# Second feed-forward's down projection as two 64-row tiles of TensorE, one expert of a pair per PSUM bank

**Trace summary.** How to read it: one execution, slowest core, us unless ns; L and a number is a source line. 1 busy time by engine, 2 the same in 40 slices (tenths; PEclk the granted TensorE clock), 3 DMA queues, 4 the chain that set the end, 5 groups by cost and what they waited for, 6 DMA issues and landing times.

```text
span 3182.7 us, 59018 instructions
## 1 busy us (share of the span) xinstructions
PE 2928.6 (92%) x18304; PEld 2197.7 (69%) x18304; DVE 2068.4 (65%) x5093; ACT 1655.9 (52%) x4105; POOL 950.4 (30%) x997
## 2 busy tenths in 40 slices
PE   5989999999999999989999999999999999899897
PEld 3677676766757667676776867668576776767666
DVE  3656666666766666666666666667666666666566
ACT  4427365373744727456274653737447274563635
POOL 4333132331423323233332323324233232332202
PEclk9989999999999999999999999999999999999899
DMA  3230020301203020030300203011030200302000
GB/s 121 73 84 1 25 71 7 88 7 34 55 7 88 8 63 27 9 87 7 85 5 20 75 7 88 7 43 46 7 88 8 71 19 10 85 7 81 7 4 4
DMA packets 146267, 129.96 MB, mean 41 GB/s; under 512 B 11568, under 2 KB 113776, under 8 KB 145520
## 3 DMA queue, kind: packets, MB, share of 16 engines
q1 hardware_dynamic: 145904, 125.47, 14.1%
HBM read 120.19 MB, written 5.24 MB: 39 GB/s over the span
## 4 chain that ended last, share of the span: by engine, by line
PE 48%; issue 22%; POOL 11%; DVE 7%; DMA 6%; ACT 4%; SPq 2%; POOLq 0%; DVEq 0%; ACTq 0%
PE PD L1336 8%; PE PA L1327 8%; PE PD L1328 8%; POOL er L569 6%; DMA er<-scratch 5%; PE PM L1089 4%; POOL er L557 3%; DVE x L1045 2%; PE PA L1107 2%; PE PD L1370 2%; PE PM L1190 2%; POOL rst L498 2%; PE PA L1111 1%; PE PA L1148 1%; PE PD L1107 1%
## 5 line engine op out<-in xcount | busy, mean ns | idle before, releaser
L663 ACT ACTIVATE er<-er,nmx 128x120 f32<-128x120 f32 x1024 | 390.0, 383 | 37.0 <-DVE nmx L884 36.8
L569 POOL TENSOR_TENSOR er<-er,rrc 128x480 f32<-128x480 f32 x256 | 251.2, 986 | 519.7 <-DVE rrc L901 519.7
L641 ACT ACTIVATE er<-er 120x512 f32<-120x512 f32 x256 | 156.7, 627 | 446.1 <-POOL er L557 418.6
L557 POOL TENSOR_TENSOR er<-er,zk 120x512 f32<-120x512 f32 x256 | 263.1, 1046 | 352.4 <-DMA er<-scratch 351.1
L1204 PE MATMUL PD<-qT,kz 128*120 128x128 f32 x2048 | 281.6, 295 | 72.1 <-DVE x L1045 36.4
L688 ACT ACTIVATE oT<-PA 128x512 f32<-128x512 f32 x288 | 170.0, 597 | 331.7 <-PE PA L1327 324.4
L536 POOL TENSOR_TENSOR v_sb<-v_sb,rkh 120x1024 f32<-120x1024 f32 x64 | 122.7, 1919 | 692.9 <-PE PA L1148 683.5
L1204 PEld LDWEIGHTS PD<-qT,kz 128*120 128x120 f32 x2048 | 255.5, 197 | 100.9 <-DVE pT_hid L847 45.2
L985 DVE TENSOR_TENSOR pT_hid<-PD,oT 128x512 f32<-128x512 f32 x288 | 194.2, 688 | 182.4 <-PE PD L1328 133.8
L1327 PE MATMUL PA<-er,w0g_sb 128*128 128x512 f32 x576 | 308.8, 619 | 0.8 <-ACT oT L688 0.8
L847 DVE SCALAR_TENSOR_TENSOR pT_hid<-er,PD 120x512 f32<-120x512 f32 x256 | 174.1, 686 | 206.6 <-ACT er L641 139.9
(11 more groups left out here) (223 smaller groups left out, 5962.3 us busy)
## 6 DMA issues: line engine op xcount, KB each, us to landing
er<-scratch SPq DMA_DIRECT2D x256, 240.0 KB, 3.9
ab<-scratch SPq DMA_DIRECT2D x256, 128.0 KB, 3.3
x_in<-x SPq DMA_DIRECT2D x16, 256.0 KB, 3.9
out<-x SPq DMA_DIRECT2D x16, 256.0 KB, 3.7
c_in<-ctx_in SPq DMA_DIRECT2D x16, 240.0 KB, 4.6
c_raw<-ctx_in SPq DMA_DIRECT2D x16, 240.0 KB, 3.1
mask_in<-mask SPq DMA_DIRECT2D x16, 240.0 KB, 3.3
w0g_sb<-w0g SPq DMA_DIRECT2D x1, 1152.0 KB, 6.0
```

The source lines that it names most:

```text
L557: pool.tensor_tensor(blk, blk, zk[:, n * HB:(n + 1) * HB].unsqueeze(2).broadcast_to([SC, HB, S]), ALU.add).then_inc(zadd, 1)
L569: pool.tensor_tensor(blk, blk, rrc[:, n % RING, :].unsqueeze(2).broadcast_to([128, HB, SC]), ALU.mult).then_inc(pnorm, 1)
L663: last = nc.scalar.activation(row, row, ACT.Exp, bias=nmx[:, n % RING, i:i + 1], scale=DH ** -0.5, accum_out=rsm[:, n % RING, i:i + 1])
```

**Timings so far.**

- median of 3 runs: 3185.11 us (3183.29 to 3196.13)
- the profiled execution's own span: 3182.7 us
- TensorE (PE) busy: 2928.6 us, 92%
- VectorE (DVE) busy: 2068.4 us, 65%
- ScalarE (ACT) busy: 1655.9 us, 52%
- GpSimd (POOL) busy: 950.4 us, 30%
- TensorE in the chain that ended last: 48%

**Computes.**

```python
g = jnp.einsum('nh,ehi->eni', x, Wg)
u = jnp.einsum('nh,ehi->eni', x, Wu)
y = jnp.einsum('eni,eih->enh', jax.nn.silu(g) * u, Wd)
routed = jnp.einsum('enh,ne->nh', y, cw)
out = routed + _mlp(x, Wg_s, Wu_s, Wd_s)
...
x = x + jnp.tanh(g_ffn[1]) * out
```

**Change tried.** The down projection of a pair was, for each sequence, one matmul over all 128 rows of `hid` against weights of 256 columns in which each expert's 128 columns are zero in the other's rows. It becomes two matmuls of 64 rows against 128 columns, on rows 0 to 63 and 64 to 127, the first expert's outputs for all four sequences in one PSUM bank and the second's in another. VectorE adds expert by expert, four adds for each, instead of two sequences at a time, and the semaphore `added` goes. The loads of the weights change only in their layout.

```diff
-        w1d_sb = sb("w1d_sb", [128, U1, 2, D])
+        w1d_sb = sb("w1d_sb", [128, U1, D])
...
                     if u >= 2:
-                        for part in range(2):
-
-                            dve.wait_ge(d_done, at("d_done", y1_job(u - 2, part if u > 2 else 0) + 1))
-                            y = bank(at, y1_job(u - 1, part)).rearrange("p (b e d) -> p b e d", b=2, e=2)
-                            for r in range(2):
-                                e = 2 * (u - 2) + r
-                                for b in range(2):
-                                    tile = x3[:, 2 * part + b, :]
-                                    step = nc.vector.scalar_tensor_tensor(tile, y[:, b, r, :], cw1[:, 2 * part + b, e:e + 1],
-                                                                          tile, ALU.mult, ALU.add)
-                                    last = r == 1 and b == 1
-                                    step.then_inc(d_done if last else added, 1)
-                                if r == 0:
-                                    dve.wait_ge(added, at("added", 3 * (2 * (u - 2) + part) + 2))
+                        for r in range(2):
+                            e = 2 * (u - 2) + r
+                            earlier = y1_job(u - 1) if r else y1_job(u - 2, min(u - 2, 1))
+                            dve.wait_ge(d_done, at("d_done", earlier + 1))
+                            y = bank(at, y1_job(u - 1, r)).rearrange("p (b d) -> p b d", b=NB)
+                            for b in range(NB):
+                                add = nc.vector.scalar_tensor_tensor(x3[:, b, :], y[:, b, :], cw1[:, b, e:e + 1],
+                                                                     x3[:, b, :], ALU.mult, ALU.add)
+                            add.then_inc(d_done, 1)
...
                     if u >= 2:
-                        for part in range(2):
-                            dst = d_bank(at, y1_job(u - 1, part), u1_job(u - 1) + 1)
-                            for i in range(2):
-                                b = 2 * part + i
-                                last = pe.matmul(dst[:, i * 256:(i + 1) * 256], hid[:, (u - 1) % 2, 0, b * S:(b + 1) * S],
-                                                 w1d_sb[:, u - 2, :, :].rearrange("p r d -> p (r d)"), start=True, stop=True)
-                            last.then_inc(d_full, 1)
+                        first = d_bank(at, y1_job(u - 1, 0), u1_job(u - 1) + 1)
+                        second = d_bank(at, y1_job(u - 1, 1), u1_job(u - 1) + 1)
+                        for b in range(NB):
+                            rows = hid[:, (u - 1) % 2, 0, b * S:(b + 1) * S]
+                            cols = slice(b * D, (b + 1) * D)
+                            up = pe.matmul(first[:, cols], rows[0:64], w1d_sb[0:64, u - 2, :], start=True, stop=True)
+                            low = pe.matmul(second[:, cols], rows[64:128], w1d_sb[64:128, u - 2, :], start=True, stop=True)
+                        up.then_inc(d_full, 1)
+                        low.then_inc(d_full, 1)
```

More of the change, by code:

```diff
@@ L58 @@
     "R1": {"lo": 1, "gate1": 1, "route1": 20},
-    "F1": {"out": 16, "added": 3 * 2 * (U1 - 1)},
+    "F1": {"out": 16},
 }
@@ L362, in flamingo_kernel @@
         route, gate_ready, route1, gate1_ready = sem("route"), sem("gate_ready"), sem("route1"), sem("gate1_ready")
-        added = sem("added")
         out_written = sem("out_written")
@@ L425, in s_l0a @@
                     for p in range(2):
-                        sp.dma_start(w1d_sb[64 * p:64 * p + 64, 0:U1 - 1, p, :], w1d[p]).then_inc(w_ffn1, 16)
-                    sp.dma_start(w1d_sb[0:64, U1 - 1, 0, :], w1ds).then_inc(w_ffn1, 16)
+                        sp.dma_start(w1d_sb[64 * p:64 * p + 64, 0:U1 - 1, :], w1d[p]).then_inc(w_ffn1, 16)
+                    sp.dma_start(w1d_sb[0:64, U1 - 1, :], w1ds).then_inc(w_ffn1, 16)
             def s_q(g, at):
@@ L1362, in t_f1 @@
                             last = pe.matmul(dst[:, b * D:(b + 1) * D], hid[0:64, 0, 0, b * S:(b + 1) * S],
-                                             w1d_sb[0:64, U1 - 1, 0, :], start=True, stop=True)
+                                             w1d_sb[0:64, U1 - 1, :], start=True, stop=True)
                         last.then_inc(d_full, 1)
                     if u >= 2:
-                        for part in range(2):
-                            dst = d_bank(at, y1_job(u - 1, part), u1_job(u - 1) + 1)
-                            for i in range(2):
-                                b = 2 * part + i
-                                last = pe.matmul(dst[:, i * 256:(i + 1) * 256], hid[:, (u - 1) % 2, 0, b * S:(b + 1) * S],
-                                                 w1d_sb[:, u - 2, :, :].rearrange("p r d -> p (r d)"), start=True, stop=True)
-                            last.then_inc(d_full, 1)
+                        first = d_bank(at, y1_job(u - 1, 0), u1_job(u - 1) + 1)
[7 more added lines that the diff above has]
+                        low.then_inc(d_full, 1)
             run_stages(pe, {"L0A": t_l0a, "KT": t_kt, "F0K": t_f0, "Q": t_q, "L0B": t_l0b, "L1": t_l1, "R1": t_r1, "F0": t_f0, "F1": t_f1})
```

**Forecast.** The prediction took nearly always busy VectorE to bound the second feed-forward: 1.3 + 0.15 - 0.5 = 0.95 us a stage, times 16: 15 us, plus perhaps a little for turning to half tiles, giving 3203 us; range 3192 to 3250.

**After the run.** The kernel now needs 0.89% more time.

The changed kernel is slower: 3219.05 us in the median of 4 runs (3206.82 to 3228.5), against 3189.61 us of the kernel before in the runs taken with it, a ratio of 1.0089 (95% interval 1.006 to 1.0119). The profiled execution is the slowest of the first four, and that of the kernel before (3182.7 us) stands at the fast end of its runs, so the 44.1 us between the two spans overstate the loss.

What follows compares the result with a forecast made beforehand.

Steps and rivals of the forecast that it cites:

- The new stall: Second feed-forward, second and third pairs: all 16 matmul instructions behind the eighth add, VectorE stalls 0.65 us, twice per stage.
- The half tiles overlap: Down projection matmuls: row tiles overlap like column tiles, 16 instructions in 1.1 us; if not, 2.3 us and some 3250 us.
- The saved waits: VectorE's adds in the second feed-forward: waiting half as often saves about 0.015 us each, 0.5 us over 32.
- The fourth pair: Second feed-forward, last pair: its second bank comes free halfway, after four adds, costing about 0.15 us.
- The sum: Per stage of the second feed-forward: 1.3 + 0.15 - 0.5 = 0.95 us, times 16: 15 us.
- TensorE's clock: Risk in the second feed-forward and the scores behind it: longer TensorE pauses may lower its clock; no size given.
- the turn to half tiles and back: TensorE turning from whole array to half tiles and back in the second feed-forward: may add a little, no separate size.
- The way to the end: End of the second feed-forward: next group's scores start 0.5 us after the last add, so VectorE delay should reach the end.
- The other side: Strongest way to end not slower: shorter matmuls hide under other work, only saved waits count, 3177 us; faster 0.05.

**Why the kernel got slower, and where the prediction was right and wrong.**

The main cause is that TensorE waits for both PSUM banks of a pair of experts before the pair's first matmul. The second bank comes free only after the eighth add of the preceding pair, so VectorE, which had been busy without a break, idles 0.65 us ahead of the second and again ahead of the third pair's adds, in 13 of the loop's 14 trips (in the other, at a lower clock of TensorE, 1.51 and 0.61 us). The kernel before with nothing but this order of waits, whole-array matmuls and all, lost as much: 1.0077 (1.005 to 1.0104) of the kernel before, against 1.0076 and 1.0089 for the full change. With the half tiles kept, but the second bank waited for only behind the first expert's matmuls, it was 1.0016 (0.9998 to 1.0035). One pass through the second feed-forward is called a stage here.

- The new stall. The prediction put all of a pair's matmuls behind the eighth add, covered by the gating product alone, and gave 0.65 us for the second and the third pair. The mechanism was right. The idle times are 0.65 and 0.65 us; counted as the prediction counted, from the start of the product to the start of the next adds, 1.33 and 1.34 us stand against 0.59 and 0.63 before, so the stalls are 0.74 and 0.71 us, together 0.15 more than forecast.
- The half tiles overlap. The prediction took 1.1 us for 16 instructions, from the column tiles of another stage. They took 1.16 us (from 387.35 to 388.51), and 1.71 us when the second half was issued behind the first: two tiles' instructions start within 0.01 us of each other, and the pairs are 0.11 us apart. The Trainium skill says under TensorEngine Tiling (Array Packing), Key Properties, that different tiles can run weight loads and matmuls in parallel; the trace agrees, with those numbers. That speed was of no use here: TensorE only pauses longer, 1.44 us, until VectorE has emptied the banks. The Trainium skill warns on the same page, under PSUM Bottleneck: "Tiling speeds up TensorE but not PSUM evacuation". The adds that empty the banks took 2.37 us for eight after and 2.41 before, so the trace agrees.
- The saved waits: this step failed. The prediction held that waiting after every fourth add, not every second, saves 0.015 us an add, 0.5 us a stage. Eight adds took 2.37 us against 2.41, so some 0.04 us for each of two sets of eight. In the trace's start times, before, only the two waits for `added` in eight adds held an add back, to 0.38 us from the one ahead of it where 0.26 is usual, and the turn to the other half of the sequences was free. After, there is one held add in eight, but it comes 0.46 us after the one ahead of it; two waits stand in front of it now, for the other expert's last add and then for the bank, and no run tells which of them adds the time. Two times 0.12 went and 0.20 came.
- The fourth pair: forecast 0.15 us, measured 0.13 (16 adds in 4.87 us, before 4.74). That the numbers agree is luck: at the full clock VectorE does not wait for TensorE ahead of this pair. Among its adds and the third pair's three are held 0.20 us each where four were held 0.12 us each, which makes 0.12 of the 0.13.
- The sum. Forecast 0.95 us a stage and 15 us; measured at the full clock 17.27 - 15.77 = 1.5 us (1.45 of the two stalls and 0.13, less 0.09 of saved waits), times 16: 24 us. (The two stages behind the loop grew by 2.1 and 0.7 us.) What lacks to the 26 to 29 us between the medians fits TensorE's clock, which the prediction named only as a risk: in five trips of the profiled execution stages of 18 us and more, 4.8 us in all, and slower scores behind them. With extra matmuls put into TensorE's pauses, no stage of the loop was longer than 17.28 us, and the ratio, 1.0083 (1.0058 to 1.0107), was the same within its interval, so this part is small and not told apart from the scatter of the runs. The few us that the prediction added for the turn to half tiles and back no run prices alone.
- The way to the end. The prediction read the scores of the next group as held back by the last add. In a trip with a slow stage they start 0.56 us before the last add ends, so they do not wait for it. In all 13 trips that go round the loop they start 2.3 to 3.5 us after TensorE's own last matmul of the stage began, in both kernels. In the last trip, which does not go round, they start 0.39 us after it in the kernel before and 0.45 us in the changed one, more than 2 us ahead of the end of the last add. The delay arrives all the same, because those last matmuls themselves stand behind the adds. What TensorE does in that time, at the turn of the loop, stays open and was not tried. The fourth pair's adds and the scores in the trip with the slow stage:

```profile
1380.36 2.37 DVE L1042 SCALAR_TENSOR_TENSOR x<-PD,cw,x 128x128 f32<-128x128 f32 x8 [0.92 <-PE PD L1366]
1382.17 6.72 PE L1198 MATMUL PD<-qT,kz 128*120 128x128 f32 x32 [1.85 <-DVE x L1042]
```

- The other side. The prediction's way to 3177 us had the shorter matmuls hidden under other work. They were not hidden, and the waits saved next to nothing.

The forecast of 3203 us was 16 us low. Of that, (1.49 - 0.95) times 16 = 8.6 us lie in the stage: 0.41 times 16 = 6.6 us is the credit for saved waits that was not there, 0.15 times 16 = 2.4 us the two stalls, less 0.3 us at the fourth pair. 4.5 us is the kernel before itself, at 3189.61 us in these runs where the forecast started from 3185.11. The 3 us that remain stay open.

**What to carry to other kernels.**

Ask when an output buffer comes free before asking how fast it can be filled: a producer that fills two buffers in one interleaved loop can only begin when the later one is free, and with three banks in rotation that means after the consumer has nearly finished. Packing TensorE's array brought a pair's matmuls from 1.89 to 1.16 us, and the kernel became slower, since VectorE set the pace and the order of the waits made it idle. In this kernel a wait is best costed from the start times of the instructions on both sides of it, not by the number of waits.

**What the runs showed of the hardware that was not expected.**

- Two half-array tiles of 64 rows run their float32 matmuls of 128 columns fully side by side: 16 instructions of two tiles took 1.16 us, pairs 0.11 us apart, and eight of one tile alone (the shared expert's) took 1.16 us too.
- An add of VectorE that must wait for the one right ahead of it starts 0.38 us after it instead of 0.26, and 0.46 us in the kernel after, where a second wait, long met, stands behind the first.
- TensorE's clock, granted at 1.00 throughout the stage in the kernel before, fell to 1.2 GHz while the stage's matmuls still ran in five of 14 trips: in four of them in the pause of 1.2 us ahead of the fourth pair, behind pauses of 1.4 and 0.9 us, in one 0.1 us behind the end of the first pause. The pair behind it then took 2.02 or 2.08 us instead of 1.16. With those pauses cut to 0.4 us and less, it fell 1.9 us or more after the stage's last matmul had begun, or not at all, and no stage was lengthened.
